# Interleaving the k and q products of a tile in a conditioned linear-attention block

### What is the reference?

```python
xn = layernorm(x) * norm_scale + norm_bias
q, k, v = xn @ Wq + bq, xn @ Wk + bk, xn @ Wv + bv
k = where(mask, -inf, k); v = where(mask, 0, v)
q = softmax(q, over the 32 columns of a head)
k = softmax(k, over the 2048 rows)
attn = einsum('bhse,bhsd->bhed', k, v)
y = einsum('bhtd,bhed->bhte', q, attn)
scale, shift = split(silu(emb) @ film_emb_W + film_emb_b)
h = (layernorm(y) * film_ns + film_nb) * (1 + scale) + shift
out = x + silu(h) @ film_out_W + film_out_b
```

### What was edited?

In the steps of tiles 4 to 12, k and q of a tile are made in one pass over the four chunks, with k and q by turns: 24 matmuls, k's last one before q's last one. The transposes of exp(q) of the tile two before, which stood between k and q, now come behind both. One step waits for both evacuations at its start. Tiles 0 to 3 and 13 to 15 and the other engines' streams are as before.

```diff
+                def project_kq(i, u):
+                    pe.wait_ge(zTl_ready, n0 + i + 1)
+                    pe.wait_ge(k_evac, n0 + i - 1)
+                    pe.wait_ge(q_evac, n0 + i - 1)
+                    high, low = zT_at(i, u)
+                    for c in range(C):
+                        first, final = c == 0, c == C - 1
+                        nc.tensor.matmul(PS[:, u, :], high[:, c, :], Wh["k"][:, c, :], start=first, stop=False)
+                        nc.tensor.matmul(PS[:, 2 + u, :], high[:, c, :], Wh["q"][:, c, :], start=first, stop=False)
+                        nc.tensor.matmul(PS[:, u, :], high[:, c, :], Wl["k"][:, c, :], start=False, stop=False)
+                        nc.tensor.matmul(PS[:, 2 + u, :], high[:, c, :], Wl["q"][:, c, :], start=False, stop=False)
+                        k_last = nc.tensor.matmul(PS[:, u, :], low[:, c, :], Wh["k"][:, c, :], start=False, stop=final)
+                        if final:
+                            k_last.then_inc(k_done, 1)
+                        q_last = nc.tensor.matmul(PS[:, 2 + u, :], low[:, c, :], Wh["q"][:, c, :], start=False,
+                                                  stop=final)
+                    q_last.then_inc(q_done, 1)
+
                 def p1_step(i, u):
                     transpose_z(b, i + 1, 1 - u)
-                    project_k(i, u)
+                    project_kq(i, u)
                     transpose_e(i - 2, u)
-                    project_q(i, u)
```

### What did one profiled run look like?

The page is one execution under the profiler, slowest core; times in us unless marked ns, Lnnn a source line. Parts: engine busy times, 40 slices in busy tenths (PEclk is TensorE's granted clock), DMA queues, the critical chain, the costliest instruction groups (busy, mean ns, idle before and its releaser), DMA issues. The chain is left out here.

```text
span 481.2 us, 7587 instructions
## 1 busy us (share of the span) xinstructions
PE 456.6 (95%) x2334; PEld 373.5 (78%) x2334; DVE 342.0 (71%) x604; ACT 233.6 (49%) x455; POOL 276.8 (58%) x320
## 2 busy tenths in 40 slices
PE   4988999999999997999999999999999999899996
PEld 2766788878777776888888878888788888788884
DVE  5779988886799845655665888888778762665553
ACT  5874333333677734555542333333265651745552
POOL 2466544441799611977783344444368980588772
PEclk9998999999999999999999999999999999999999
DMA  8801011100222410343441121111100000043333
GB/s 245 282 24 44 22 44 44 44 23 0 89 88 66 154 45 0 110 132 132 132 139 59 44 65 29 36 44 46 44 1 1 0 1 1 22 148 124 126 129 110
DMA packets 19398, 34.76 MB, mean 72 GB/s; under 512 B 2572, under 2 KB 2600, under 8 KB 19368
## 3 DMA queue, kind: packets, MB, share of 16 engines
q1 hardware_dynamic: 19352, 34.38, 22.2%
q10 hardware_dynamic: 16, 0.00, 0.0%
HBM read 25.99 MB, written 8.39 MB: 71 GB/s over the span
## 5 line engine op out<-in xcount | busy, mean ns | idle before, releaser
L673 ACT ACTIVATE z<-PS,filmB,filmA 128x128 f32<-128x128 f32 x128 | 48.9, 458 | 49.8 <-PE PS L1109 49.8
L367 POOL TENSOR_TENSOR exp_q<-exp_q,rq 128x512 f32<-128x512 f32 x26 | 27.3, 1051 | 65.9 <-DVE rq L758 65.9
L406 POOL TENSOR_TENSOR z_low<-z,z_high 128x512 fp32r<-128x512 f32 x32 | 45.7, 1432 | 27.5 <-ACT z_high L589 27.5
L1103 PE MATMUL PS<-Wo_high,ek_high 128*128 128x512 f32 x128 | 53.4, 417 | 1.6 <-DVE ek_low L1048 0.9
L510 ACT ACTIVATE exp_q<-eq 128x512 f32<-128x512 f32 (+1 forms) x32 | 20.2, 633 | 70.0 <-PE PS L1109 49.0
L1103 PE MATMUL PS<-Wk_high,zT_high 128*128 128x512 f32 x120 | 50.8, 423 | 0.1
L1103 PE MATMUL PS<-ek_high,z_high 128*128 128x512 f32 x128 | 50.8, 397 | 0.0
L1105 PE MATMUL PS<-Wo_high,ek_low 128*128 128x512 f32 x128 | 50.4, 393 | 0.0
L1040 DVE TENSOR_TENSOR z<-PS,z 128x512 f32<-128x512 f32 x32 | 22.1, 691 | 39.4 <-PE PS L1105 39.0
L1104 PE MATMUL PS<-Wo_low,ek_high 128*128 128x512 f32 x128 | 50.0, 391 | 0.0
L1105 PE MATMUL PS<-ek_high,z_low 128*128 128x512 f32 x128 | 50.0, 390 | 0.0
(11 more groups left out here) (152 smaller groups left out, 1084.9 us busy)
## 6 DMA issues: line engine op xcount, KB each, us to landing
xs<-in_x SPq DMA_DIRECT2D x62, 256.0 KB, 2.7
out<-z SPq DMA_DIRECT2D x32, 256.0 KB, 2.1
z<-in_L_cond_film_emb_W SPq DMA_DIRECT2D x16, 256.0 KB, 2.7
k<-in_L_cond_Wk SPq DMA_DIRECT2D x4, 256.0 KB, 5.6
k<-in_L_cond_Wq SPq DMA_DIRECT2D x4, 256.0 KB, 6.8
eq<-in_L_cond_Wv SPq DMA_DIRECT2D x1, 1024.0 KB, 7.4
eq<-in_L_cond_film_out_W SPq DMA_DIRECT2D x1, 1024.0 KB, 7.8
z<-in_x SPq DMA_DIRECT2D x2, 256.0 KB, 2.9
```

Of the source, the lines that this page charges most:

```text
L367: g.tensor_tensor(heads(es[:, :]), heads(es[:, :]), per_head(rq[:, u, :]), ALU.mult).then_inc(en_ready, 1)
L406: g.tensor_tensor(z_l[:, i % RING, :], z32[:, i, :], z_h[:, i % RING, :].bitcast(F32), ALU.subtract).then_inc(zl_ready, 1)
L673: a.activation(s32[:, u, cols], PS[:, T_BANK[u], cols], ACT.Silu, bias=filmB[:, c, b:b + 1], scale=filmA[:, c, b:b + 1]).then_inc(silu_rea ...
L1103: nc.tensor.matmul(out_ps, lh, rh, start=start, stop=False)
```

### How fast was the old version?

| | before |
|---|---|
| time, median of 3 runs | 482.76 us (482.69 to 482.9) |
| profiled execution: its own time, its span | 482.92 us, 481.2 us |
| PE, products | busy 456.6 us, 95% |
| DVE (VectorE) | busy 342.0 us, 71% |
| POOL (GpSimd) | busy 276.8 us, 58% |
| ACT (ScalarE) | busy 233.6 us, 49% |
| mean of one matmul Wq_low x zT_high, 128x512 | 390 ns |
| PE waiting for DVE's normalised tile (L1109 for L718), sum | 7.9 us, 7 times |
| PE waiting for POOL's scaled exp(q) (L1109 for L367), sum | 1.4 us, 3 times |

### What happened to the run time?

The kernel now needs 0.95% more time.

| | before | after |
|---|---|---|
| time, median of 4 runs | 482.83 us (482.69 to 483.16) | 487.31 us (486.01 to 489.6) |
| ratio, 95% interval | | 1.0095 (1.0075 to 1.0114) |
| profiled execution: its own time, its span | 482.92 us, 481.2 us | 486.01 us, 484.3 us |
| PE busy | 456.6 us, 95% | 456.1 us, 94% |

The kernel is 4.5 us slower, and its runs lie further apart: two near 486.1, the others 488.47 and 489.6. The profiled run is the fastest of them, so its trace accounts for 3.1 us. TensorE did the same work in the same time; it waited more.

What follows compares the result with a forecast made beforehand. The prediction took TensorE to set the pace in the steady first stage. The loop saving was eaten by waits, and 2.2 us lost per batch gave 482.8 + 4.4 = 487.2; it predicted 487.1 us, range 484.8 to 489.6.

Steps and rivals of the forecast that it cites:

- The change adds and removes no product: Tiles 4 to 12 on TensorE: the same products before and after, so at most a switch from transposes to products is saved.
- Two groups of transposes side by side save 0.08 us per tile, and waits in the loop eat that: First-stage loop: one switch less saves 1.4 us over 18 tiles; waits of 0.1 to 0.2 us per tile leave about nothing.
- The exit costs 2.2 us per batch: Behind the last looped tile: normalised last tile ready at T+6.85, T being the products' end; 6.85 - 4.21 - 0.44 = 2.2 us lost.
- All that follows hangs on TensorE, so the loss stays: Behind the first stage's loop: the exit loss, 4.4 us for both batches, is expected to stay in the sum.
- So the sum is 4.4 us: Whole kernel: 2.2 us lost per batch at the loop's exit, 4.4 for both, giving 482.8 + 4.4 = 487.2 us.

### Why was the prediction right, and where a step was missed?

The prediction was 487.1 us, in 484.8 to 489.6, for a measured 487.31. Direction and size came out, but not every term, and the closeness of the number is in part luck.

The main cause of the loss: at the exit of the first stage's loop, in the steps behind tile 12, TensorE waits about 2 us in each batch for the normalised last tile, where it waited 0.4. In the trace the last tile's transposes start 6.67 us after tile 12's products end, and started 4.21 us after them before. Two runs show that it is the exit and not the interleaving: with the changed step in tile 12 alone the kernel took 488.75 us, with it in tiles 4 to 7 alone 482.91, where the kernel before had 482.84 beside both.

Point by point:

- *The change adds and removes no product.* Right, and the order of the products does not change TensorE's pace: a step's 24 products and the one group of transposes ahead of them take 5.90 us interleaved (96.56 to 102.46), and 5.90 to 5.93 us as k and then q.
- *Two groups of transposes side by side save 0.08 us per tile, and waits in the loop eat that.* Half right. A step without a wait takes 6.33 to 6.35 us instead of 6.40, and some steps take 6.4 to 6.5. By the timelines the steps of a batch together gained 0.3 us, where about nothing was forecast. The forecast had TensorE want the normalised tile 6.6 to 6.7 us after a tile's products, where its own figures (two stretches of 3.21 us less 0.08, and 0.44 for the other group) give 6.8; the trace has 6.8 too, and the tile is there after 6.6 to 6.8. The 0.08 itself was taken from lengths of 0.48 and 0.39 us, which differ by 0.09; the steps are 0.05 to 0.07 us shorter.
- *The exit costs 2.2 us per batch.* Right in mechanism, a little large: with tile 12 alone changed, each batch loses 1.99 and 1.97 us up to the last tile's transposes. The chain was forecast to set them off 6.85 us after the products, and did so after 6.67 us; 0.14 us of the difference lies between the head sums and the end of the normalisation, 5.26 us instead of 5.4. With the 0.3 us gained in the loop, the whole change loses 1.75 and 1.68 us.
- *All that follows hangs on TensorE, so the loss stays.* Right. From the last tile of batch 0 to tile 5 of batch 1 it is 170.80 us before and after.
- *So the sum is 4.4 us.* Here a term was missed. Up to the last tiles the trace has 3.4 us of loss, and the execution with the trace (486.01 us, 3.1 us over the one before) has no more than that. The rest of the median comes from runs of 488.47 and 489.6 us, which have no trace. Three other kernels with the same wait at the exit show what can be added: with tile 12 alone changed, and in both kernels with k late and the transposes of exp(q) among the products, the granted clock fell to its 1.2 GHz level behind a wait of 2.02 or 2.03 us, and the stretch to the maximum took 9.4 to 9.6 us instead of 8.0, 1.3 to 1.6 us per drop. The forecast took a wait to cost its own length.

The sum of 4.4 us was 1.0 us too large for the waits and the loop (0.2 at each exit and 0.3 in each batch's loop), and it left out what the slower runs lose besides. The two errors nearly cancel in the median, and that is luck.

Why the chain got late: from one normalisation to the next VectorE's work is a chain of 6.1 us (6.14 in the trace) in a tile of 6.4, and two things at once were moved behind the products, the arrival of k and the freeing of the exp(q) buffer. Each alone is enough. With only the transposes of exp(q) moved the last tile came 6.68 us after the products (488.05 us), with only k late 5.94 us (487.35 us). Inside the loop that costs next to nothing, as TensorE wants the normalised tile a whole step later, 6.8 us after the products; at the exit it has only one k and two groups of transposes, 4.6 us, ahead of the last tile. With five old steps ahead of it, the chain had caught up and the last tile came after 4.22 us.

What stays open is the cause of the spread of the changed kernel's runs. The run of 489.6 us has a mean granted clock of 0.990, against 0.996 in that of 486.01, which would fit drops at the exits: a trace with one such drop has 0.993. But the run of 488.47 us has 0.996 like the quick ones, so nothing measured shows a further drop in it, and two drops at the exits would be 3.2 us at most, where 489.6 lies 3.6 above 486.0. A drop at the start of batch 0 is a second candidate: with the changed step in tiles 4 to 7 alone three runs of ten took 3 us more, and the traced one of them lost 2.8 us there. Open too is whether some order of VectorE's work would free the exit. Taking the last tile's normalisation ahead there removed that wait but made new ones of 0.70 and 1.98 us, 489.36 us in all.

### What carries over to other kernels?

When work on the saturated engine is reordered inside a loop, cost it at the loop's exit as well: where a partner engine's chain (6.1 us here) is nearly as long as the step (6.4 us), the lag that a reordering gives the partner is nearly free as long as whole steps follow, and is paid behind the last one. Keep the old order in the last steps if the new one is wanted at all; here that brought the time back to 482.91 us. Count a new wait of a few microseconds on TensorE not only at its length but also at what the clock may lose behind it, and look at the spread of the runs, not only at the profiled one.

### What did the runs show of the hardware that was not expected?

- A wait of 2.02 to 2.03 us on TensorE was followed in some cases by a stretch at the 1.2 GHz level and in others not, in one execution even: 8.03 us for the stretch behind one such wait, 9.36 behind the next. The drops cost 1.3 to 1.6 us, and 2.8 us behind a wait of 3.01 us.
- A drop of the clock costs nothing where another engine sets the pace. Behind a wait of 2.01 us in batch 0 the changed kernel took 7.56 us for a step at a granted clock of 0.78, and the kernel with the changed step in tiles 4 to 7 alone 5.98 us for the same step at 1.00; the transposes of the next tile came 9.57 and 9.59 us after those of this one, as they wait for VectorE.
- Alternating k and q between PSUM banks, with the same transposed tile as weights four times in a row, gives no faster matmuls: 5.90 us for a step's 24 products and one group of transposes interleaved, 5.90 to 5.93 us not.
